# A GNN kernel: its edge-count matrix is built from lists walked four tiles per turn, with four one-hot buffers

**Profile.** The page is one execution under the profiler, slowest core; times in us unless marked ns, Lnnn a source line. Parts: engine busy times, 40 slices in busy tenths (PEclk is TensorE's granted clock), DMA queues, the critical chain, the costliest instruction groups (busy, mean ns, idle before and its releaser), DMA issues. The chain is left out here.

```text
span 6756.8 us, 99330 instructions
## 1 busy us (share of the span) xinstructions
PE 3858.7 (57%) x16487; PEld 2283.7 (34%) x16516; DVE 3367.9 (50%) x11091; ACT 1181.6 (17%) x3845; POOL 3053.4 (45%) x3024
## 2 busy tenths in 40 slices
PE   2500610002666666775865999466666467777775
PEld 1300300000111112343433466233333256666663
DVE  5967910003555555443133033544444567777776
ACT  0000000000111110000012022100000155555553
POOL 0027877770000004884750000477777347666660
PEclk9999999999665668887978999555555589999996
DMA  8611111226111114645734765111111234444441
GB/s 128 87 38 47 40 51 53 54 50 23 70 62 70 62 70 163 210 165 164 262 109 145 274 210 170 49 52 52 52 52 52 44 104 126 119 120 119 119 116 29
DMA packets 717323, 672.98 MB, mean 100 GB/s; under 512 B 487544, under 2 KB 616297, under 8 KB 698086
## 3 DMA queue, kind: packets, MB, share of 16 engines
q1 hardware_dynamic: 607446, 442.47, 23.8%
q0 software_dynamic: 109568, 227.77, 12.1%
q10 hardware_dynamic: 144, 1.28, 0.1%
HBM read 528.30 MB, written 142.96 MB: 99 GB/s over the span
## 5 line engine op out<-in xcount | busy, mean ns | idle before, releaser
L487 POOL DMA_INDIRECT gathered<-node_table,idx x576 | 628.4, 1091 | 1190.5 <-ACT idx L475 1026.9
L861 POOL DMA_INDIRECT bucketed_edges<-edge_rows,idx x784 | 824.1, 1051 | 680.9 <-issue 658.4
L1305 POOL DMA_INDIRECT gathered<-node_table_xq,idx x832 | 796.7, 958 | 453.8 <-issue 228.0
L360 POOL DMA_INDIRECT gathered<-node_table,idx x816 | 773.8, 948 | 294.1 <-issue 197.8
L375 PE MATMUL ps<-onehots,gathered 128*128 128x128 f32 x1632 | 642.4, 500 | 434.4 <-DMA gathered<-node_table,idx 434.0
L1215 PE MATMUL ps<-onehots 128*128 128x512 bf16 x1152 | 558.3, 556 | 279.5 <-DVE onehots L1242 270.3
L434 PE MATMUL ps<-gathered,junk 128*128 128x512 f32 x1182 | 605.7, 621 | 128.0 <-DMA gathered<-edge_counts 128.0
L375 PEld LDWEIGHTS ps<-onehots,gathered 128*128 128x128 f32 x1632 | 407.9, 312 | 668.8 <-DMA gathered<-node_table,idx 668.2
L1240 DVE TENSOR_SCALAR onehots<-iota_b,side_rows,bF 128x128 bf16<-128x128 bf16 x722 | 227.0, 314 | 397.1 <-issue 205.6
L1133 PE MATMUL ps<-tabs,ones 49*128 49x416 f32 x4 | 3.1, 934 | 708.3 <-DVE tabs L1088 708.3
L1394 PE MATMUL ps<-Wh,attend_slots 128*128 128x128 f32 x1664 | 368.8, 307 | 48.7 <-issue 45.2
(11 more groups left out here) (354 smaller groups left out, 7231.2 us busy)
## 6 DMA issues: line engine op xcount, KB each, us to landing
gathered<-edge_counts SPq DMA_DIRECT2D x99, 1280.0 KB
edge_counts<-gathered SPq DMA_DIRECT2D x49, 1280.0 KB
gathered<-edge_counts SPq DMA_DIRECT2D x56, 896.0 KB
bucketed_edges<-edge_rows SPq DMA_DIRECT2D x52, 544.0 KB, 12.1
edge_rows<-bucketed_edges SPq DMA_DIRECT2D x208, 128.0 KB
gathered<-edge_counts SPq DMA_DIRECT2D x48, 512.0 KB
side_rows<-edge_counts SPq DMA_DIRECT2D x48, 512.0 KB
gathered<-node_table,idx POOLq DMA_INDIRECT x1392
```

What stands on the lines that cost most here:

```text
L360: nc.gpsimd.indirect_dma_start(g[:, k, :], None, table, bass.IndirectOffsetOnAxis(m.idx[:, k:k + 1], 0)).then_inc(S["landed"][k], 16)
L487: nc.gpsimd.indirect_dma_start(g[:, k, :], None, a.table, bass.IndirectOffsetOnAxis(m.idx[:, k:k + 1], 0)).then_inc(S["landed"][k], 16)
L861: nc.gpsimd.indirect_dma_start(a.bucketed, bass.IndirectOffsetOnAxis(m.idx[:, k:k + 1], 0), m.erow[:, k, :], None).then_inc(S["scattered"] ...
L1305: nc.gpsimd.indirect_dma_start(g[:, k, :], None, a.table2, bass.IndirectOffsetOnAxis(m.idx[:, k:k + 1], 0)).then_inc(S["landed"][s], 16)
```

**Old kernel.**

| what | value |
| --- | --- |
| time, median of 3 runs | 6751.4 us (6748.8 to 6753.6) |
| profiled execution | 6758.6 us, span 6756.8 us |
| busy over the span | PE 57%, DVE 50%, POOL 45%, ACT 17% |
| stage "build" | about 1633 to 2598 us of the span |
| in 2000 to 2200 us | PE busy 136.2 us, DVE 111.3 us, ACT 28.4 us, granted TensorE clock 0.61 |
| buckets (blocks) / lists | 49 / 147 |

**Task.**

```python
for _ in range(K):                                   # K = 2
    msg = norm[:, None] * x[src]
    agg = jax.ops.segment_sum(msg, dst, num_segments=n)
    x = (1.0 - ALPHA) * agg + ALPHA * h
...
x = _layernorm(x + _L0_gnn_ref(x, edge_index, ...), axis=-1)   # then hypergraph, light, attention layers
```

**Modification.** The lists count turns of four tiles (`G` is 4) in place of two, rounded up, so that the last turn of a list may walk tiles beyond its end; their one-hots match no wanted column or row. There are four buffers for each one-hot; the row one-hots move to another tile of SBUF, `attend_slots`. The row numbers of a block, 128 b to 128 b + 127, are written once per bucket to one of two float32 tiles (`block_iota`), with a wait for that write, and the row one-hot compares this tile with the edges' row numbers. Before, each tile's instruction took the bfloat16 numbers 0 to 127 and had the block's offset as a second pointer operand.

```diff
--- before.py
+++ after.py
@@ -1078,7 +1078,7 @@
     first, past = m.lists[PB, 0:NR], m.lists[PB, 6:6 + NR]
     rows = m.gather[0:1, 6 * BT:6 * BT + 2 * NR * NB].rearrange("p (c b) -> p c b", b=NB)
     rowsI = m.gather[0:1, 6 * BT + 2 * NR * NB:6 * BT + 3 * NR * NB].bitcast(I32).rearrange("p (c b) -> p c b", b=NB)
-    pairs, ends = (m.gather[0:1, 7 * BT + j * NB * NR:7 * BT + (j + 1) * NB * NR] for j in range(2))
+    fours, ends = (m.gather[0:1, 7 * BT + j * NB * NR:7 * BT + (j + 1) * NB * NR] for j in range(2))
     halves = lambda t: t.rearrange("p (h t) -> p h t", h=2)
     with phase(nc, "lists", "dve cmp marked counted taken listed rows") as (S, block):
         @block.vector
@@ -1115,14 +1115,14 @@
             for q in range(NR):
                 first_tile, n = rows[:, q, :], rows[:, NR + q, :]
                 step(V.tensor_copy(first_tile, m.ps[0:1, 5, q * NB:(q + 1) * NB]))
-                step(V.tensor_scalar(n, m.ps[0:1, 5, (NR + q) * NB:(NR + q + 1) * NB], 1.0, None, ALU.add))
+                step(V.tensor_scalar(n, m.ps[0:1, 5, (NR + q) * NB:(NR + q + 1) * NB], float(G - 1), None, ALU.add))
                 step(V.tensor_copy(rowsI[:, q, :], n))
-                step(V.tensor_scalar(rowsI[:, q, :], rowsI[:, q, :], 1, None, ALU.arith_shift_right))
-                step(V.tensor_copy(by_bucket(pairs)[:, :, q], rowsI[:, q, :]))
-                step(V.scalar_tensor_tensor(first_tile, by_bucket(pairs)[:, :, q], float(LO), first_tile, ALU.mult, ALU.add))
+                step(V.tensor_scalar(rowsI[:, q, :], rowsI[:, q, :], 2, None, ALU.arith_shift_right))
+                step(V.tensor_copy(by_bucket(fours)[:, :, q], rowsI[:, q, :]))
+                step(V.scalar_tensor_tensor(first_tile, by_bucket(fours)[:, :, q], float(LO), first_tile, ALU.mult, ALU.add))
                 step(V.tensor_copy(table[:, :, q], first_tile))
-            step(V.tensor_tensor_scan(ends, m.ones[0:1, 0:1].to_broadcast([1, NB * NR]), pairs, 0.0, ALU.mult, ALU.add))
-            step(V.tensor_tensor(ends, ends, pairs, ALU.subtract))
+            step(V.tensor_tensor_scan(ends, m.ones[0:1, 0:1].to_broadcast([1, NB * NR]), fours, 0.0, ALU.mult, ALU.add))
+            step(V.tensor_tensor(ends, ends, fours, ALU.subtract))
             step(V.tensor_copy(table[:, :, NR], by_bucket(ends)[:, :, 0]))
 
         @block.tensor
@@ -1148,12 +1148,13 @@
 
     rows = [m.gather[:, e * KW:(e + 1) * KW] for e in range(2)]
     low = m.oh[:, :, :].rearrange("p t n -> p (t n)").bitcast(BF16)
-    ohd = [low[:, e * WB:(e + 1) * WB] for e in range(2)]
-    ohs = [low[:, 2 * WB + e * P:2 * WB + (e + 1) * P] for e in range(2)]
+    ohd = [low[:, e * WB:(e + 1) * WB] for e in range(G)]
+    ohs = [m.pads[:, 0:G * P // 2].bitcast(BF16)[:, e * P:(e + 1) * P] for e in range(G)]
+    block_iota = [m.pads[:, (2 + e) * P:(3 + e) * P] for e in range(2)]
     iotaI = m.hid[:, :, :].rearrange("p t d -> p (t d)").bitcast(I32)[:, 0:WB]
     iotaK = m.junk[:, :, :].rearrange("p t d -> p (t d)").bitcast(FP16)[:, 0:WB]
     zeros = m.zerob[:, 0:1].to_broadcast([P, KB])
-    with phase(nc, "build", "iota dve ready used summed emptied stored*2") as (S, block):
+    with phase(nc, "build", "iota dve ready used summed emptied block stored*2") as (S, block):
 
         def walk(eng, body):
 
@@ -1197,7 +1198,7 @@
         @block.tensor
         def _(pe):
             T = nc.tensor
-            pe.sem_inc(S["used"], 2)
+            pe.sem_inc(S["used"], G)
             pe.sem_inc(S["emptied"], NK)
 
             def body(b, e, u):
@@ -1208,8 +1209,8 @@
                         T.matmul(m.ps[:, k, :], m.zerob[:, :], zeros, start=True, stop=False)
                     n, before = at[r][1], at[r][2]
                     with pe.Fori(0, n) as j:
-                        c = pe.snap((before + j) * 2)
-                        for h in range(2):
+                        c = pe.snap((before + j) * G)
+                        for h in range(G):
                             pe.wait_ge(S["ready"], c + (h + 1))
                             for k in range(k0, k1):
                                 last = T.matmul(m.ps[:, k, :], ohs[h], ohd[h][:, (k - k0) * KB:(k - k0 + 1) * KB], start=False, stop=False)
@@ -1223,22 +1224,23 @@
             V, step = nc.vector, chain(v, S["dve"])
             v.sem_inc(S["stored"][0], 16)
             v.sem_inc(S["stored"][1], 16)
-            step(V.tensor_scalar(m.bF[:, :], m.iota[:, 0:NB], -float(P), None, ALU.mult))
+            step(V.tensor_scalar(m.bF[:, :], m.iota[:, 0:NB], float(P), None, ALU.mult))
             v.wait_ge(S["iota"], 1)
             step(V.tensor_copy(iotaK, iotaI))
 
             def body(b, e, u):
                 at = lists(v, mybir.EngineType.DVE, b)
+                V.tensor_scalar(block_iota[e], m.iota[:, :], m.bF[:, bass.ds(b, 1)], None, ALU.add).then_inc(S["block"], 1)
+                hold(v, S["block"], b + 1)
                 for r, (k0, k1) in enumerate(PARTS):
                     w = (k1 - k0) * KB
                     lo, n, before = at[r]
                     with v.Fori(0, n) as j:
-                        c = v.snap((before + j) * 2)
-                        t = v.snap(nc.s_assert_within(lo + j * 2, 0, BT, skip_runtime_bounds_check_because="a list ends at the last tile"))
-                        for h in range(2):
+                        c = v.snap((before + j) * G)
+                        t = v.snap(nc.s_assert_within(lo + j * G, 0, BT, skip_runtime_bounds_check_because="a list ends at the last tile"))
+                        for h in range(G):
                             v.wait_ge(S["used"], c + (h + 1))
-                            V.tensor_scalar(ohs[h], m.iotab[:, :], m.meta[:, bass.ds(t + h, 1), 2], m.bF[:, bass.ds(b, 1)],
-                                            ALU.subtract, ALU.is_equal)
+                            V.tensor_scalar(ohs[h], block_iota[e], m.meta[:, bass.ds(t + h, 1), 2], None, ALU.is_equal)
                             V.tensor_scalar(ohd[h][:, 0:w], iotaK[:, 0:w], m.meta[:, bass.ds(t + h, 1), 1], -float(k0 * KB),
                                             ALU.subtract, ALU.is_equal).then_inc(S["ready"], 1)
```

**Forecast.** VectorE and its sequencer were to bound narrow tiles, TensorE wide ones. Narrow +32, wide -60, shift +15 and run ahead about -12 us sum to -25 us: 6726 us, range 6685 to 6772 us.

**After the run.** The kernel now needs 0.66% more time.

The changed kernel takes 6795.1 us, median of 8 runs (6784.8 to 6803.0), against 6748.8 us (6743.0 to 6755.2) before: ratio 1.0066, 95% interval 1.0055 to 1.0077. It is slower by 46 us. The prediction was 6726 us.

A forecast was written before the change was run, and what follows sets the result against it.

The forecast's parts named there:

- the count of turns: Matrix build: 146 narrow and 215 wide turns of two become about 98 and 117 of four, 860 tiles for 722.
- the narrow turn of four: Narrow tiles of the build: about 3.6 us a turn against 2.2 us for a turn of two, +32 us in all.
- the pace of a tile: Narrow tiles: 0.88 us a tile, bound by VectorE and its sequencer, plus 0.4 us idle at a turn's head.
- 0.1 us a tile: Row comparison: gain from one register operation less before each first comparison and one pointer less, by dropping the block's offset.
- the wide tiles: Wide turns of the build: four buffers let TensorE run nearly without a gap, about 4.6 us a turn, -60 us.
- a run ahead over list ends: List ends, where VectorE waits for TensorE: a deeper run ahead gives back perhaps 12 us.
- the shift's head: Head of each bucket: the new block shift adds some 0.3 us x 49 = +15 us.
- The strongest way to be slower: Build: removed register operation was hidden, TensorE's handover still stalls, padding costs about 40 us net: 6790 us; slower 0.18.

The follow-up runs named there:

- the kernel with the first part in pairs: Changed kernel with two buffers per one-hot in place of four, and narrow lists counted and walked in turns of two again: 6685.3 us, ratio 0.9905.
- the run with less work per narrow tile: Changed kernel with the narrow lists' column comparison over 256 columns in place of 512, a probe: 6791.9 us in one run.

**Why the prediction was wrong.**

**The main cause of the loss is the padding of the lists, walked at the pace of VectorE's sequencer.** Rounding every list to four tiles makes 856 tiles of 722. With that rounding alone, in turns of two as before, the kernel took 6908 us against 6747 us, and the stage 157.5 us more. Turns of four with four buffers take 73 us of that back (1121.6 to 1048.9 us in the stage), the block shift another 28 us, and 56 us are left. Against the kernel with the block shift alone, the best stage on record (927.9 us), turns of four cost 93 us: 78 us in the narrow tiles, 12 us in the wide ones. With the narrow lists back in turns of two (760 tiles) their turns took 74 us less than in fours.

**Right: the count of turns.** The prediction read 146 narrow and 215 wide turns from the rows, three narrow pairs per bucket, and forecast 97 or 98 narrow and 117 wide turns of four. The trace has 97 and 117. Three narrow pairs do become two fours, which is the worst case of the rounding: six tiles to eight.

**Wrong in size: the narrow turn of four.** It was put at 3.6 us, a loss of 32 us in all; it takes 3.92 us when another narrow turn follows, and the loss is 54 us. Two terms were mis-sized. The first is the pace of a tile: 0.88 us was read from the second tile of a pair and used for all four, but with the old comparison the later tiles of a turn of four are 0.96 us apart, and the turn takes 4.16 us. The second is "0.1 us a tile" for the register operation removed: the shift brings a narrow turn of four from 4.16 to 3.92 us, 0.06 us a tile. One fused operation does go. But every tile after the first of a turn has its index made from the turn's (`t + h`), which now takes one plain register operation more in the row comparison: its line has 1498 plain ones, the 856 with the mark of the wait and 642 for the three later tiles of 214 turns. Per tile the sequencer had 2924 / 722 = 4.0 fused and 2653 / 722 = 3.7 plain operations before, and 2667 / 856 = 3.1 fused and 4011 / 856 = 4.7 plain ones after, on the lines of the two comparisons and the wait ahead of them. In turns of two, where half the tiles are first tiles, the shift brought 0.16 us a narrow turn; in a turn of four the three later tiles are 0.92 us apart, where the forecast had 0.78 us.

**Wrong in mechanism: the wide tiles, and the largest miss.** They were to gain 60 us, because four buffers would let TensorE run without a gap and set the pace at 4.6 us a turn. Their turns took 632 us before and after; with the 19 us of the new bucket heads taken off they gained 19 us. The step that failed is the wait: the 191.5 us that the profile before put down to TensorE were read as a wait that buffers end. No wait of VectorE for a buffer shows: the record of its sequencer that has the wait's mark started within 0.051 us of the one ahead of it in all 722 tiles, as within 0.058 us in all 856 after the change. With two buffers in place of four under turns of four real waits of 18.8 us appear, and the stage is 18.6 us longer. So the register work of VectorE's sequencer set the pace of wide tiles too, before and after. TensorE does not bound them: it still waited 323 us for VectorE's one-hots, before 270 us. For the same reason the 12 us that a run ahead over list ends was to give back did not come.

A wide turn inside a bucket takes 4.76 us, 0.16 us over the forecast. The last wide turn of a bucket takes 1.65 us more than that, where the pair had 0.78 us more. Of the difference 0.39 us is the new head; part of the rest is the third part's longer register work, 1.25 us a tile against 1.07 us, now for four tiles in each list whether it has them or not.

**The sum.** The stage was forecast 25 us shorter and came out 56 us longer. Of the 81 us between, 41 are the wide tiles, 22 the narrow ones, 12 the run ahead, 4 the heads, and 2 the last bucket's last turn.

**Right: the price of the shift's head.** It was put at 0.3 us a bucket, and 0.39 us was measured. As a part by itself the block shift is a gain, 29 us with turns of two kept.

**The other side was named, with the right number by luck.** The strongest way to be slower was given as narrow turns of 3.9 us and wide ones of 4.9 us, with padding dearer than its return: 6790 us, with a chance of 0.18. The total was within 5 us, and the narrow turn and the cost of padding were right. Its two reasons were not: the register operation removed was not hidden (the shift is worth 28 us under turns of four), and no handover from TensorE stalls. The profile before had already shown 0.21 us of "issue" before narrow tiles, which no buffer could remove, and the three pairs that become two fours. A sum that calls one engine the new bound ought to have been tried with the old bound left in place.

Narrow tiles show the sequencer's part directly: before the later tiles of a narrow turn VectorE idles 0.16 us in the changed kernel, and 0.23 us with the shorter comparison, while register operations of 45 and 173 ns stand in its sequencer's rows.

**What stays open.** The attention stage, with its code unchanged, took 1162 us before, 1148 us after, and 1081 us in the kernel with the first part in pairs. Its loop turns, from every 32nd gather to the next, are about 40.4 or about 44.4 us long: before, the first 6 of 25 were short; after, the first 6 were, and four of the later ones took 41.4 to 41.9 us; with the first part in pairs all 25 were short. At the head of the loop the records of VectorE's sequencer have a gap of 2.9 to 4.0 us after the branch in 24 of 25 turns, before and after, and of no more than 0.3 us at these 24 places in the kernel with the first part in pairs. Five of the first six turns, all short, begin with this gap too, so it is not shown to be the cause of the slow pace, and what brings it was not tried. In the profiled executions the attention stage gave back 14 us, the hop stages between the build and it 7 us, and other stages 10 us. The kernel with the shift alone had 1168 us in attention, so its gain does not come from there. That the row one-hots lie in another tile was not tried by itself.

**What to carry to other kernels.**

Before a loop over short lists is unrolled, count the items that it will walk when every list is rounded up: here lists walked as six tiles became eight, and 134 extra tiles, 1.18 us each in turns of two, outweighed the turn heads saved. Where the idle time before an instruction is marked "issue", look at the sequencer's own rows: here a comparison 67 ns shorter bought nothing in the narrow tiles (0.92 us apart with both), and two further buffers bought 18.6 us of a stage of 1039.1 us, while the register work taken off by the shift bought 28 us. Before a wait that the profile names is believed, see whether the sequencer's own record with the wait's mark starts late: here 191.5 us of named waits held none. Split a change of two parts: one of these, kept alone, made the kernel 29 us faster.

**What the runs showed of the hardware.**

- A compare of 512 float16 columns took 353 ns and one of 1,024 took 486 ns (changed kernel, means of 388 and 468), one of 256 columns 286 ns (the run with less work per narrow tile). One of 128 float32 columns with one pointer operand took 286 ns (changed kernel), one of 128 bfloat16 columns with two pointer operands 314 ns (before).
- On VectorE's sequencer the fused register operation on the line of the changed row comparison took 173 ns in the median, as did the one on the line of the column comparison; both comparisons read an operand indexed by the loop. On the line of the wait a fused one took 70 ns, a plain one 45 ns.
- The branch of the tile loop before had a record of 50 to 80 ns on VectorE's sequencer, 56 ns in the median. Where it looped, 214 times, the next record started 0.19 to 0.22 us after the branch's own start in 182 cases, and 0.29 to 0.38 us after it in the other 32. TensorE's branch of the same loop had 76 to 228 ns, 207 ns in the median.
- In these kernels the wait ahead of a row comparison, whose addresses come from the loop, was marked on a register operation of VectorE's sequencer, and 0.42 us (0.37 us after the change) lay from that record's start to the comparison's. None of these records started late before the change (0.051 us after the one ahead of it at most), and yet 191.5 us of idle time stood against TensorE. Where one did start late, with two buffers under turns of four, it started 27 to 28 ns after TensorE's update of the semaphore.
- A loop of identical code, the attention stage's, ran in two paces, about 40.4 and 44.4 us a turn, in one execution: before, 6 of 25 turns were short. In the kernel with the first part in pairs, which differs from it only in earlier stages, all 25 were.
